# Second normalisation and top-two routing in one stage; main attention opened head by head

**Profile.** One profiled execution on the slowest core, in us unless ns is written; L12 is line 12 of the kernel. 1 busy time (PEld: TensorE's weight loads), 2 busy tenths in 40 slices (PEclk: granted clock), 3 DMA queues, 4 the chain that ended last, 5 costly groups with the idle time before them and its releaser, 6 DMA issues. The chain is left out here.

```text
span 3558.4 us, 44702 instructions
## 1 busy us (share of the span) xinstructions
PE 2956.0 (83%) x14760; PEld 1666.4 (47%) x14761; DVE 2357.1 (66%) x3837; ACT 1392.3 (39%) x1627; POOL 775.0 (22%) x495
## 2 busy tenths in 40 slices
PE   7814899547999976999799799896999999999986
PEld 4513688547999962222232232222444444444443
DVE  5558566465766745777667667672787787777673
ACT  1100333123555521455455445463344444433331
POOL 2300455313444431011011011000221121122110
PEclk9955899858999986899999999997999999999998
DMA  3110344532332223330330430301011011011011
GB/s 123 58 45 0 83 109 92 106 127 72 78 63 61 58 49 53 67 58 15 63 58 8 71 58 8 59 8 48 13 34 46 10 46 46 13 51 57 7 46 60
DMA packets 121860, 189.33 MB, mean 53 GB/s; under 512 B 35453, under 2 KB 85650, under 8 KB 115280
## 3 DMA queue, kind: packets, MB, share of 16 engines
q1 hardware_dynamic: 94960, 152.80, 16.9%
q0 software_dynamic: 26752, 34.64, 6.1%
HBM read 124.65 MB, written 61.08 MB: 52 GB/s over the span
## 5 line engine op out<-in xcount | busy, mean ns | idle before, releaser
L2036 DVE TENSOR_REDUCE main_neg_max_half<-main_test 128x1 f32<-128x512 f32 x1024 | 652.5, 686 | 234.4 <-PE main_test L1859 227.4
L1966 ACT ACTIVATE main_probs<-main_score 128x1024 f32<-128x1024 f32 x512 | 501.3, 1023 | 441.8 <-PE main_score L1874 441.3
L1859 PE MATMUL main_test<-main_k_stack,main_q_stack 96*128 96x512 bf16 x1024 | 387.6, 411 | 119.7 <-DVE main_neg_max_half L2036 79.2
L2565 ACT ACTIVATE packed_probs<-packed_score 128x1024 f32<-128x1024 f32 x256 | 262.6, 1026 | 397.2 <-PE packed_score L2445 394.1
L2684 DVE TENSOR_REDUCE packed_neg_max_half<-packed_test 128x1 f32<-128x512 f32 x512 | 332.8, 686 | 94.9 <-PE packed_test L2426 91.0
L1859 PEld LDWEIGHTS main_test<-main_k_stack,main_q_stack 96*128 96x128 bf16 x1024 | 86.2, 98 | 529.3 <-DVE main_neg_max_half L2036 473.0
L1874 PE MATMUL main_score<-main_q_stack,main_k_stack 98*128 98x512 bf16 x1024 | 313.4, 390 | 19.8 <-ACT main_mod L1950 6.0
L1886 PE MATMUL main_acc<-main_probs,main_v 128*32 128x512 f32 x2048 | 278.9, 617 | 4.7 <-DVE main_context L2028 4.4
L2457 PE MATMUL packed_acc<-packed_probs,packed_v 128*64 128x512 f32 x1024 | 262.7, 620 | 0.0
L2426 PE MATMUL packed_test<-packed_k_a,packed_q_a 128*128 128x512 f32 x512 | 208.3, 449 | 56.6 <-DVE packed_neg_max_half L2684 46.5
L2629 POOL TENSOR_TENSOR packed_q_a<-packed_raw_q,packed_q_a 64x1024 fp32r<-64x1024 f32 x32 | 76.4, 2389 | 661.6 <-DVE packed_k_a L2681 616.2
(11 more groups left out here) (401 smaller groups left out, 6178.3 us busy)
## 6 DMA issues: line engine op xcount, KB each, us to landing
keep_ffn_w_raw<-in_l_w SPq DMA_DIRECT2D x16, 1024.0 KB, 6.4
keep_ffn_w_raw<-in_l_w SPq DMA_DIRECT2D x24, 512.0 KB, 4.4
main_q_stack<-scratch_q_parts SPq DMA_DIRECT2D x48, 256.0 KB, 9.4
main_k_stack<-scratch_k_parts SPq DMA_DIRECT2D x48, 256.0 KB, 18.7
packed_rden<-scratch_rden SPq DMA_DIRECT2D x32, 256.0 KB, 3.6
scratch_q_parts<-main_parts SPq DMA_DIRECT2D x8, 768.0 KB, 3.8
scratch_k_parts<-main_parts SPq DMA_DIRECT2D x8, 768.0 KB, 5.8
scratch_xn<-linattn_xn SPq DMA_DIRECT2D x4, 1024.0 KB, 6.6
```

Source lines behind the costliest of these rows:

```text
L1859: pe.matmul(take_test()[:, :], q_stack[0:STACK, h, t * P:(t + 1) * P], k_stack[0:STACK, h, chunk_at(chunk)], start=True, stop=True).then_i ...
L1966: act.activation(probs[t % 2][j][:, :], take_unit()[:, :], ACT.Exp).then_inc(unit_used, 1)
L2036: dve.tensor_reduce(neg_max_half[:, x // QC, x % QC:x % QC + 1], take_test()[:, :], AX.X, ALU.max, negate=True).then_inc(test_used, 1)
L2565: act.activation(probs[h % 2][t % RING][:, :], take_unit()[:, :], ACT.Exp).then_inc(unit_used, 1)
```

**Old kernel.**

| what | value |
|---|---|
| median of 3 runs | 3563.53 us (3563.14 to 3566.5) |
| the profiled execution, time / span | 3560.13 / 3558.4 us |
| TensorE busy | 2956.0 us (83%) |
| VectorE busy | 2357.1 us (66%) |
| ScalarE busy | 1392.3 us (39%) |
| `second_norm`, first DMA to last logits kept | 690.65 to 742.76 us |
| `top_two`, first instruction to last | 744.95 to 811.59 us |
| main attention, first DMA to last result issued | 1315.21 to 2453.4 us |
| first score of a maximum (L1859) | 1378.62 us |
| matmuls that spread reciprocals (L1868) | 64 records, median 594 ns |
| SyncE stack loads (L1753), issue to landing, median | q 9.4 us, k 18.7 us |
| granted TensorE clock, 1378 to 1426 us | 0.50 |

**Task.**

```python
xn = layernorm(x)
gates = softmax(xn @ wn(gate_v, gate_g).T + gate_b)     # 8 experts, two are taken per token
# ... expert FFN over the chosen tokens, added to x ...
q, k, v = (xn @ W + b per head)                         # 16 heads of 16 features
scores = q @ k.T / sqrt(16) * sigmoid(xn @ cg_W + ...)  # one factor per query and head
ctx = softmax(scores) @ v
ctx = ctx * 0.3 + causal_ctx * 0.7                      # two more attentions follow
```

**Patch.**

`second_norm` and `top_two` become one stage. The weights of the next stage are read during the normalisation, the moments of a sequence are taken before the one ahead is normalised, the gate's norm is computed between two sequences, the lists are built in four quarters of 16 token-tile pairs, and the low parts of the weights are made by VectorE instead of GpSimd.

In main attention the first weights are waited for one by one, the first stacks are loaded as head 0, heads 1 to 3, heads 4 to 7, the denominators are taken between the q and the k stack loads, and the reciprocals are spread by four DMAs that broadcast each row to 16 partitions, so that one VectorE operation over 1024 columns takes the place of the matmuls and two operations over 512.

```diff
@@ top_two -> second_norm_and_top_two
+                sequence(0)
                 for n, raw in keep.raw1.items():
                     sp.dma_start(raw[:, :, :].rearrange("p a b -> p (a b)"), d[f"l1_{n}"][0:P, :]).then_inc(raw_in, 16)
+                for b in range(1, BATCH):
+                    sequence(b)
...
-            @block.gpsimd
-            def _(pool):
-                pool.wait_ge(high_done, 1)
-                for n, raw in keep.raw1.items():
-                    pool.tensor_tensor(keep.parts1[n][1][:, :, :], raw[:, :, :], keep.parts1[n][0][:, :, :].bitcast(F32), ALU.subtract)
...
-                pe.wait_ge(hot_ready, 1)
                 for n in range(pairs):
+                    if n % some == 0:
+                        pe.wait_ge(hot_ready, n // some + 1)
+                    last = pe.matmul(list_sums, one_hot[:, n, :], entry[:, n, :, :].rearrange("p f b -> p (f b)"), start=n == 0, stop=n == pairs - 1)
...
+                moments(0)
+                for b in range(BATCH):
+                    if b + 1 < BATCH:
+                        moments(b + 1)
+                    normalise(b)
+                    if b == 0:
+                        dve.wait_ge(weights_in, 16)
+                        dve.tensor_tensor(gate_square[:, :, :], gate_vT[:, :, :], gate_vT[:, :, :], ALU.mult).then_inc(squares_ready, 1)
...
+                for q in range(QUARTERS):
+                    mine, tiles = slice(q * some, (q + 1) * some), slice(q * some % NT, q * some % NT + some)
+                    per_block = [P, some, BLOCKS1]
+                    after(dve.tensor_tensor(entry[:, mine, 0, :], lane[:, None, 0:BLOCKS1].to_broadcast(per_block), block_of[:, mine, None].to_broadcast(per_block), ALU.is_equal))
+                    after(dve.tensor_scalar(entry[:, mine, 1, :], entry[:, mine, 0, :], own[:, :], None, ALU.mult))
+                    after(dve.tensor_tensor(entry[:, mine, 2, :], entry[:, mine, 0, :], tile_of[:, tiles, None].to_broadcast(per_block), ALU.mult))
+                    dve.tensor_tensor(one_hot[:, mine, :], lane[:, None, :].to_broadcast([P, some, P]), low[:, mine, None].to_broadcast([P, some, P]), ALU.is_equal).then_inc(hot_ready, 1)
                 after(dve.memset(keep.slot1_token[:, :], int(NOBODY)))
+                dve.wait_ge(high_done, 1)
+                for n, raw in keep.raw1.items():
+                    last = dve.tensor_tensor(keep.parts1[n][1][:, :, :], raw[:, :, :], keep.parts1[n][0][:, :, :].bitcast(F32), ALU.subtract)
+                    if n == "w1":
+                        dve.wait_ge(list_done, 1)
...
@@ main_attention
+FIRST_HEADS = (0, 1), (1, GROUP)
...
+                def take_denominators(turn):
                     sp.wait_ge(context_ready, turn + 1)
                     sp.dma_start(d["den"], context[HD:P:32, :]).then_inc(den_out, 16)
                     sp.wait_ge(den_out, turn * 16 + 16)
                     sp.dma_start(den[:, :], d["den"].rearrange("j (r n) -> (j r) n", n=GROUP * SEQ // P)).then_inc(den_in, 16)
+
+                def spread_denominators(turn):
                     sp.wait_ge(rden_ready, turn + 1)
                     sp.dma_start(d["rden"].rearrange("j (r n) -> (j r) n", n=GROUP * SEQ // P), den[:, :]).then_inc(rden_out, 16)
                     sp.wait_ge(rden_out, turn * 16 + 16)
                     wait(sp, result_ready, turn)
-                    sp.dma_start(rden[HD:P:32, :], d["rden"]).then_inc(rden_in, 16)
+                    for j in range(GROUP):
+                        sp.dma_start(rden[32 * j:32 * j + HD, :], d["rden"][j, :].partition_broadcast(HD)).then_inc(rden_in, 16)
...
                 def turn(b, first, last):
-                    sp.wait_ge(unit_used, plan.units_before(b))
-                    if not last:
-                        load_xT(b + 1)
-                    store_parts(b, 1)
-                    load_stacks(b, 1)
                     for g in range(GROUPS):
-                        if g == 2 and not last:
+                        if g == 0:
+                            if first:
+                                store_parts(b, 1)
+                            sp.wait_ge(unit_used, plan.units_before(b))
+                            sp.nop(nofuse=True)
+                            stacks = b, 1
+                        elif g == 2 and not last:
                             store_parts(b + 1, 0)
                             sp.wait_ge(unit_used, plan.scored(b, 2 * ST - 1, last))
                             sp.nop(nofuse=True)
-                            load_stacks(b + 1, 0)
+                            stacks = b + 1, 0
+                        else:
+                            stacks = None
+                        if stacks:
+                            load_stack(0, *stacks)
+                        if not (first and g == 0):
+                            take_denominators(b * GROUPS + g - 1)
+                        if stacks:
+                            load_stack(1, *stacks)
                         if not (first and g == 0):
                             spread_denominators(b * GROUPS + g - 1)
+                        if g == 0 and not last:
+                            load_xT(b + 1)
...
+                    if not last:
+                        store_parts(b + 1, 1)
...
-        if t == self.NORMAL_AT and not (first and g == 0):
-            tests += [("den", g - 1, chunk) for chunk in range(QC)]
...
+                def normalise(number, g):
+                    into = result[g % 2]
+                    dve.wait_ge(rden_in, (number + 1) * 16 * GROUP)
+                    wait(dve, result_out, (number - 1) * 16 * GROUP)
+                    dve.scalar_tensor_tensor(into[:, :], context[:, :], 1.0 - CAUSAL_W, rden[:, :], ALU.mult, ALU.mult)
+                    dve.drain()
+                    dve.tensor_scalar(into[:, :], into[:, :], bias_v[:, g:g + 1], None, ALU.add).then_inc(result_ready, 1)
```

More of the change, by code:

```diff
@@ L879, in _ @@
                 all_experts(dve, expert)
[L882 to L996, removed]
@@ L1030, in roots_of_sums, with second_norm_and_top_two @@
     return act.activation(keep.norm["w2"][:, :], sums[:, DIM:2 * DIM], ACT.Sqrt)
-def top_two(nc, d, keep):
+def second_norm_and_top_two(nc, d, keep):
     wide = EXP * NT
     pairs = TOP * NT
+    QUARTERS = 4
+    some = pairs // QUARTERS
     with ExitStack() as stack:
-        m = Mem(nc, stack, "toptwo")
+        m = Mem(nc, stack, "norm2")
+        x = m.sb("x", [P, NT, DIM])
+        xnT = m.sb("xnT", [P, 2, DC, SEQ])
         gate_vT = m.sb("gate_vT", [P, DC, EXP])
+        gate_square = m.sb("gate_square", [P, DC, EXP])
+        stats = m.sb("stats", [P, BATCH, ST, 6])
+        mean_var = m.sb("mean_var", [P, BATCH, ST, 2])
+        rstd = m.sb("rstd", [P, BATCH, ST])
+        eps = m.sb("eps", [P, 1])
         gate_g = m.sb("gate_g", [P, EXP])
@@ L1071, in top_two @@
         listed = m.sb("listed", [P, 3, BLOCKS1])
-        bank = m.banks(5)
+        bank = m.banks()
+        LOGITS_BANK, LIST_BANK, PREFIX_BANK, SUMS_BANK = 4, 5, 6, 7
+        gate_sums, list_sums = bank[LIST_BANK][:, 0:EXP], bank[LIST_BANK][:, 256:256 + 3 * BLOCKS1]
+        prefix_before, prefix_every = bank[PREFIX_BANK][:, 0:wide], bank[PREFIX_BANK][:, wide:2 * wide]
+        norm_sums = bank[SUMS_BANK]
+        weights_in = m.sem("weights_in")
+        x_in = [m.sem(f"x_in{b}") for b in range(BATCH)]
+        const_ready = m.sem("const_ready")
+        stats_ready = m.sem("stats_ready")
+        std_ready = m.sem("std_ready")
+        xn_ready = m.sem("xn_ready")
+        xn_stored = m.sem("xn_stored")
+        transposed = m.sem("transposed")
+        xnT_ready = m.sem("xnT_ready")
+        xnT_stored = [m.sem(f"xnT_stored{i}") for i in range(2)]
+        logits_done = m.sem("logits_done")
+        logits_kept = m.sem("logits_kept")
         consts_in = m.sem("consts_in")
@@ L1108, in _, with root, sequence @@
             def _(act):
-                act.wait_ge(summed, 1)
-                act.activation(scale[:, :], bank[0][:, 0:EXP], ACT.Sqrt).then_inc(root_done, 1)
+                act.wait_ge(const_ready, 1)
+                def root(b):
+                    act.wait_ge(stats_ready, b + 1)
+                    act.activation(rstd[:, b, :], mean_var[:, b, :, 1], ACT.Sqrt, bias=eps[:, :]).then_inc(std_ready, 1)
+                def sequence(b):
+                    wait(act, xnT_stored[b % 2], b // 2 * 16)
+                    for g in range(2 * DC):
+                        c, quad = g % DC, g // DC
+                        act.wait_ge(transposed, b * 4 + g + 1)
+                        act.activation(xnT[:, b % 2, c, quad * 512:(quad + 1) * 512], bank[g][:, :], ACT.Copy).then_inc(xnT_ready, 1)
+                        if g == 1 and b + 2 < BATCH:
+                            root(b + 2)
+                    act.wait_ge(logits_done, b + 1)
```

(100 more changed lines are left out.)

81 lines of the change are left out of this document (36 added, 45 removed).

**After the run.** The kernel now needs 2.7% less time.

| | before | after |
|---|---|---|
| median of 4 runs | 3563.34 us (3556.99 to 3566.5) | 3467.89 us (3460.92 to 3471.76) |
| ratio to before | | 0.9732, 95% interval 0.971 to 0.9754 |
| span of the profiled execution | 3558.4 us | 3470.1 us |

What follows compares the result with a forecast made beforehand. The prediction took three places, each bound by something else; in the turns it weighed the denominator chain most. Stage 21, opening 20, denominators 43, and matmuls with end 14 sum to 98 us: 3466 us, 8 in 10 between 3430 and 3500.

Steps and rivals of the forecast that it cites:

- the opening of main attention: Main attention's start: TensorE no longer waits 21.90 us for all k stacks of eight heads; with weights taken singly, -20 us.
- the fused stage: Normalisation and top-two in one stage: barrier wait, GpSimd's low parts and list matmuls shrink, -21 us in all.
- the end: End of main attention: the end chain loses 2 us.
- the denominators: Main attention's turns: taken between q and k stacks, they should be there by step 3, ending most VectorE waits, -43 us.
- the matmuls: Main attention's turns: those spreading the reciprocals stretch a half-step by about 0.8 us in 15 groups; removal gives -12 us.
- weights waited for one by one: Opening of main attention: taking the weights singly gives another 2 us.
- The wait for the barrier and the constants: Between normalisation and top-two: in one stage nothing stands between last logits and their first use, -9 us.
- The scan and the subtraction: Top-two: VectorE's operations, slow while GpSimd made the low parts, get faster with GpSimd out, -7 us.
- The lists in quarters: Top-two: of 9.29 us of list matmuls after VectorE, only the last 2.3 us stay behind, -7 us.
- The second low part at the end: End of the fused stage: VectorE pays about 2 us for it.
- The rival: Main attention: late reciprocals and k stacks cost some 20 us in seven groups (140 us), near 3605 us; chance of slower 0.02.

**Why the prediction was right in sum, and where its steps missed.**

The changed kernel took 3467.9 us against 3563.3 us before; 3466 us was forecast as a sum of 98 us. By the traces, the opening of main attention gave 25.2 us (20 forecast), the turns behind it 52.9 us (55), the fused stage 13.0 us (21) and the end 1.7 us (2). The 55 us for the turns were two terms: 43 us for the denominators, which was too small, and 12 us for the matmuls, which came to nothing. That the sum came out within 2 us is luck: what the first and the opening gave beyond the forecast made up for the other two.

The turns of main attention in four kernels, from the transpose of the first maxima to the last context copy, one trace each:

| turns, us | spreading by matmuls | by transfers |
|---|---|---|
| SyncE's order as before | 1013.3 (the kernel before) | 1001.3 |
| SyncE's new order | 958.5 | 960.4 (the changed kernel) |

**The main cause: the denominators no longer queue behind stacks and stores.** The forecast took 43 us for this. In the kernel before, VectorE stood 55.0 us in 8 waits for the softmax denominators; after, 7.1 us in 2. The new order with the matmuls kept shortens the turns by 1013.3 - 958.5 = 54.8 us, all that they gained (52.9 us). That is more than the forecast's 43 us and than the 47.9 us of waiting that went. The forecast gave no reason for taking 43 of the 51 us of waits that it hoped to remove, and it did not count the clock: TensorE was at 1.2 GHz for about 88 us of the turns before and for 35 us with the new order and the matmuls kept. How much of the 54.8 us is clock was not measured apart. With the old order put back in the changed kernel, the waits were 48.0 us, the turns 40.9 us longer and the kernel took 3517.0 us. The gain has two parts that the forecast did not tell apart: with only the denominators moved behind both stack loads the turns were 23.8 us longer than in the changed kernel, and the kernel took 3494.3 us; the other 17.1 us come from the next sequence's input and the stores of the q and k parts, which left the start of a turn.

**The opening of main attention.** Forecast 20 us, since TensorE stood 21.90 us before the first score for the loads of eight heads (the stacks), when one head's were enough to begin, and 2 us for weights waited for one by one. The first test came 24.3 us earlier. With all eight heads' stacks loaded at once, the first test came 22.9 us later again and the kernel took 3496.1 us. Right in mechanism, 4 to 5 us too small: the one head's loads landed sooner, and TensorE waited 0.46 us for them. The weights brought 24.3 - 22.9 = 1.4 us.

**The fused stage** (normalisation and top-two in one). Forecast 21 us, measured 13.0 us between the two traces, and 16.2 us against a kernel with only the two stages put back. The wait for the barrier and the constants between them was forecast at 9 us, and 10.4 us went. The scan and the subtraction that ran beside GpSimd fell from 4.38 and 4.09 us to 0.69 and 0.42 us, 7.4 us (7 forecast); with the two stages, and GpSimd's work, put back they took 3.99 and 4.10 us again. The lists in quarters brought 4 us instead of 7: VectorE's operations in quarters took 23.5 us where the whole ones took 21.5 us, and the last quarter's 16 matmuls took 3.38 us where 9.29 / 4 = 2.3 us was assumed. That is the clock: it was 0.50 in the last three quarters, each 3.38 us, and 1.00 in the first, which took 1.81 us; before, over all 64 matmuls, it was 0.72. The second low part at the end took 2.3 us (2). What the forecast lacked was the normalisation itself: its last logits came 7.3 us later, about 2 us by new work and order, the rest because TensorE ran at 1.2 GHz through the second and third sequence. In six traces with one stage this happened five times, and the normalisation took 54.4 to 59.5 us; as a stage of its own it took 52.1 and 57.1 us in two traces.

**The step that failed: "The spreading matmuls stretch a half-step by about 0.8 us in 15 groups: -12 us".** These are the matmuls that spread the reciprocals of the denominators over 16 rows. With them put back in the changed kernel the turns took 958.5 us against 960.4 us, and the kernel 3472.9 us, 5.0 us more, of which 1.5 us are in the stage's end. In the turns' traces the 12 us are not there; two more traces with the changed turns' code (of the kernels with the first stacks loaded at once and with the two stages put back) had 963.7 and 963.8 us.

The forecast looked at the work that leaves TensorE and not at what replaces it: one VectorE block of 1.21 + 0.75 us, the multiplication by the reciprocals and the addition of the bias, in which no test buffer comes free. TensorE stood 1.5 to 1.7 us behind it in 13 of the 16 groups, against 0.4 to 0.5 us with the matmuls, and in eight of the 13 its clock fell to 1.2 GHz after that. In the three groups where neither trace has a fall, the changed kernel was 0.9 to 1.0 us shorter than with the matmuls, so the 0.8 us was right in size; in the eight it was 0.7 to 3.5 us longer, and over all 13 it was 7 us longer, of which the opening and the end of the turns, where no such fall stands, gave 5 us back. With the multiplication cut into two pieces between tests the gaps were at most 0.56 us, no fall followed, the turns took 935.7 us and the kernel 3443.5 us.

So the kernel without the matmuls and without the block has turns 958.5 - 935.7 = 22.8 us shorter than the one with the matmuls, 1.5 us for each of 15 groups. Not all of that need be the matmuls: no run kept them and moved the multiplications in between tests.

In the old order the two upper cells of the table differ by 12.0 us, as much as was forecast, but 7 us of that is a shorter wait for denominators (48.0 against 55.0 us). The kernel with the old order and no matmuls spread over 25 us in its own runs (3501.65 to 3526.42), so whether the removal brings more in the old order is left open.

**The rival.** It was that k stacks and reciprocals would now come late, TensorE stand at the tests and VectorE at its multiplication, and the kernel end near 3605 us. TensorE waited for a k stack once, the 0.46 us of the opening. VectorE's only waits for the reciprocals were 10.4 us in 2, both in the last two groups, where the new trace has no stack loads.

**What to carry to other kernels.**

A small transfer on a critical round trip should be issued ahead of bulk loads on the same queue, and its landing read in the queue's own timeline, not in the median of the transfer. When work is moved off the busiest engine, ask how long the engine that takes it over is away from the buffers that the busiest one waits for, and read the granted clock behind the gap; cut that work into pieces no longer than the buffers can bridge. A forecast that adds terms should be tested term by term, since a right sum can hide a term that is zero.

**What the runs showed of the hardware.**

- TensorE's granted clock fell from 1.0 to 0.5 behind eight of 13 gaps of 1.5 to 1.7 us in stretches that are otherwise dense (the first of them in a stretch of 2 us in which it was busy 0.41 us); behind the other five, as long, it stayed at 1.0. With gaps of at most 0.56 us at the same places it fell behind none of 13. A fall lasted 3.4 us in six of the eight groups and 10.2 us in two, and made the group 1.6 or 4.4 us longer than one with the gap alone (an estimate from the differences between groups).
- The Trainium skill says in "TensorE: Matmul & The Clock Gate", section "What's actually happening", that the point of the rise varies from run to run. This case agrees: the same normalisation code had its last logits at 54.4 us in one trace and at 59.3 to 59.5 us in five.
- VectorE's scan of 128x256 took 4.38 us and a subtraction 4.09 us while GpSimd subtracted two tensors of 128x2048, and a reduction between them 0.42 us, as without it; after, with GpSimd out, they took 0.69 and 0.42 us, and with it back in the two stages 3.99 and 4.10 us. "GPSIMD Engine Reference" of the Trainium skill, section "Specifications", says that GpSimd shares its SBUF interfaces with VectorE and contends with VectorE instructions that have two SBUF inputs. The trace agrees: the scan and the subtraction have two, the reduction one.
